# A two-layer graph and expert kernel: the last ranks two chunks earlier, the bias gathers ahead of the stores

**Profiler page.** One profiled execution on the slowest core, in us unless ns is written; L12 is line 12 of the kernel. 1 busy time (PEld: TensorE's weight loads), 2 busy tenths in 40 slices (PEclk: granted clock), 3 DMA queues, 4 the chain that ended last, 5 costly groups with the idle time before them and its releaser, 6 DMA issues.

```text
span 324.7 us, 7386 instructions
## 1 busy us (share of the span) xinstructions
PE 310.6 (96%) x2009; PEld 171.9 (53%) x2010; DVE 219.0 (67%) x823; ACT 200.2 (62%) x547; POOL 68.6 (21%) x67
## 2 busy tenths in 40 slices
PE   7999999999999999999999999999999999999991
PEld 3556666666666665677767773333333333333330
DVE  3999999999999994065556776466664444444440
ACT  3988797797797797653345454685535555555520
POOL 1210000000000000950000020016585444333322
PEclk9999999999999999999999999999999999999998
DMA  7950089600000000095051068605344223111110
GB/s 220 359 150 0 2 286 389 230 0 0 0 0 0 0 1 2 6 377 201 34 193 36 32 194 283 238 3 177 122 147 130 87 84 98 54 65 53 62 53 7
DMA packets 16922, 35.54 MB, mean 109 GB/s; under 512 B 1798, under 2 KB 2602, under 8 KB 16894
## 3 DMA queue, kind: packets, MB, share of 16 engines
q1 hardware_dynamic: 11694, 21.77, 19.2%
q0 software_dynamic: 3616, 10.61, 10.6%
q10 hardware_dynamic: 1584, 2.84, 2.3%
HBM read 30.01 MB, written 6.30 MB: 112 GB/s over the span
## 4 chain that ended last, share of the span: by engine, by line
PE 74%; DVE 8%; issue 3%; DMA 2%; POOL 1%; DVEq 0%; ACT 0%; POOLq 0%; ACTq 0%
PE bankA L1488 14%; PE bankA L1607 12%; PE bankB L1607 12%; PE bankA L1425 9%; PE bankB L1450 8%; PE bankC L1469 8%; DVE ring L915 3%; PE bankC L1645 2%; PE bankT L1598 2%; PE bankT L1515 1%; PE bankR L1408 1%; DMA w2x<-in_L_ffn_b,exp_row 1%; PE bankR L1523 1%; DMA mid<-node_rows,node_i 1%; PE bankA L1719 1%
## 5 line engine op out<-in xcount | busy, mean ns | idle before, releaser
L915 DVE TENSOR_SCALAR ring<-tabs,lists 128x280 bf16<-128x280 f16 x330 | 79.3, 284 | 1.1
L602 ACT ACTIVATE ring<-tabs,lane_half 128x128 bf16<-128x128 f16 x208 | 65.8, 394 | 0.1
L1488 PE MATMUL bankA<-beta,lhs 128*128 128x512 f32 x200 | 53.9, 408 | 0.0
L1425 PE MATMUL bankA<-ring 128*128 128x280 bf16 (+27 forms) x603 | 46.3, 228 | 0.7 <-DVE ring L915 0.6
L1607 PE MATMUL bankA<-w2x,part 128*64 x96 | 43.5, 593 | 0.8 <-DVE w2x L1175 0.8
L1609 PE MATMUL bankA<-w2x,part 128*64 128x512 f32 x96 | 43.5, 593 | 0.0
L1425 PEld LDWEIGHTS bankA<-ring 128*128 128x128 bf16 x603 | 40.2, 97 | 3.9 <-DVE ring L915 1.2
L1488 PEld LDWEIGHTS bankA<-beta,lhs 128*128 128x128 f32 x200 | 35.4, 189 | 6.6 <-issue 0.2
L753 ACT COPY w2x<-w_sb 128x2048 f32 x13 | 24.8, 1907 | 21.9 <-PE bankB L1609 16.1
L744 ACT ACTIVATE part<-bankC,b1T 128x64 f32<-128x64 f32 x96 | 21.2, 327 | 26.3 <-PE bankC L1645 25.4
L1450 PE MATMUL bankB<-w_graph,xT 128*128 128x512 f32 x80 | 37.0, 605 | 0.0
(11 more groups left out here) (234 smaller groups left out, 480.4 us busy)
## 6 DMA issues: line engine op xcount, KB each, us to landing
w_sb<-in_L_ffn_W SPq DMA_DIRECT2D x8, 1024.0 KB, 10.0
w2x<-in_L_ffn_W SPq DMA_DIRECT2D x8, 1024.0 KB, 11.7
node_rows<-w2x ACTq DMA_DIRECT2D x10, 257.0 KB, 3.2
w2x<-in_x SPq DMA_DIRECT2D x9, 256.0 KB, 7.5
w_graph<-in_L_gnn_wn SPq DMA_DIRECT2D x4, 256.0 KB, 5.1
w_graph<-in_L_gnn_wc SPq DMA_DIRECT2D x1, 1024.0 KB, 7.1
tabs<-tables POOLq DMA_DIRECT2D x1, 380.0 KB, 6.7
bias_b<-in_L_gnn_bias POOLq DMA_DIRECT2D x1, 256.0 KB, 5.5
```

The lines of the kernel that those rows point to most:

```text
L602: last = nc.scalar.activation(ring[:, r, 0:P], iota16[:, 0:P], ACT.Sign, scale=-1.0, bias=lane_half[:, bass.ds(i * TPC + r, 1)])
L915: last = V.tensor_scalar(ring[:, r, P:OH], iota16[:, :], key[:, bass.ds(i * TPC + r, 1)], 1.0 if r in on_act else 2.0, ALU.is_equal, ALU.mult)
L1425: last = mm(bankA[q][:, col:col + n], ring[:, r, 0:P], ring[:, r, P + k0:P + k0 + n], start=start, stop=True, skip_group_check=True)
L1488: last = mm(bankA[par][:, :], lhs[:, par, d, :], beta[:, a, d, :], start=(d, a) == first, stop=True, skip_group_check=True)
```

**Starting point.**

| | us |
|---|---|
| median of 3 runs | 325.65 (325.61 to 325.88) |
| the profiled execution | 326.67 |
| its span | 324.7 |
| TensorE busy (matmuls) | 310.6, 96% of the span |
| VectorE busy | 219.0, 67% |
| ScalarE busy | 200.2, 62% |
| GpSimd busy | 68.6, 21% |

**Computes.**

```python
def _L0_gnn_ref(x, wc, wn, bias, edge_index):
    alpha = x @ wc
    beta = x @ wn
    src, dst = (edge_index[0], edge_index[1])
    sums = jax.ops.segment_sum(beta[dst], src, num_segments=x.shape[0])
    counts = jax.ops.segment_sum(jnp.ones_like(src, dtype=beta.dtype), src, num_segments=x.shape[0])
    return alpha + sums / counts[:, None] + bias

def _L0_ffn_ref(xt, Wr, br, W1, b1, W2, b2):
    probs = jax.nn.softmax(xt @ Wr + br, axis=-1)
    G = jnp.max(probs, axis=-1)
    idx = jnp.argmax(probs, axis=-1)
    h1 = jax.nn.relu(jnp.einsum('nh,ehf->nef', xt, W1) + b1)
    eo = jnp.einsum('nef,efh->neh', h1, W2) + b2
    return G[:, None] * jnp.take_along_axis(eo, idx[:, None, None], axis=1)[:, 0, :]

x = x + _L0_gnn_ref(_layernorm(x), wc, wn, bias, edge_index)
x = x + _L0_ffn_ref(_layernorm(x), Wr, br, W1, b1, W2, b2)
```

**Modification.** Two edits. TensorE's last ranks are issued after the first chunk of `up(2)` rather than after its third; the transposes `h_turn(1)` stay after its second. In GpSimd's loop, the gather of b2 for round j + 2 is issued before the store of round j rather than after it; the gather of rows stays after the store.

```diff
                 for j in range(R1 + 2, R1 + LEAD):
                     gather_rows(j)
                 for j in range(R):
-                    store_result(j)
                     if j + 2 < R:
                         gather_b2(j + 2)
+                    store_result(j)
                     if j + R1 + LEAD < R:
                         gather_rows(j + R1 + LEAD)
...
-                up(2, 0, {1: lambda: h_turn(1), 2: last_ranks})
+                up(2, 0, {0: last_ranks, 1: lambda: h_turn(1)})
                 pe.wait_ge(s("w2_loaded"), 16 * NEXP)
                 down(0, 0, last_slots)
                 down(1, 1)
```

**Estimate beforehand.** The prediction took TensorE, 96% busy, to bound the rounds of the experts. Gaps of 0.55 + 0.75 = 1.30 us, with perhaps 0.1 to 0.3 us for pipelining, gave 325.65 - 1.45 = 324.2 us, range 323.5 to 325.0.

**After the run.** Change in run time: -0.48%.

The changed kernel took 324.17 us (median of 5 runs, 323.75 to 324.57) against 325.65 us before (over five runs 325.59 to 326.12): a ratio of 0.9952, 95% interval 0.9937 to 0.9967, which is 1.1 to 2.1 us less. The granted TensorE clock of the profiled executions was 0.996 of full speed before and 0.994 after, so a faster clock is no part of it.

What follows compares the result with a forecast made beforehand.

Steps and rivals of the forecast that it cites:

- two gaps of TensorE, each closed by one edit: Ahead of last_slots in down 0, 0.55 us for VectorE's slots; ahead of down 3, 0.75 us for its copy of W2.
- TensorE bounds this part, so only its gaps count: In the rounds of the experts TensorE is 96% busy, so only what shortens one of its few gaps counts.
- The ranks cost TensorE the same wherever they stand: Ranks issued two chunks earlier: their own cost on TensorE was claimed unchanged.
- What follows the slots keeps its distance: Behind last_slots, node numbers, row gathers and TensorE's next transposes all come earlier by the same 0.55 us.
- The copy of W2 for `down(3)` stood behind the bias of round 2, and this behind a store: Ahead of down 3: VectorE waited 3.06 us on the gather, issued at 231.03 though its buffer was free at 228.38.
- The gather lands soon enough: Round 2's bias gather, issued about 2.3 us earlier, lands near 232.4; W2's copy precedes TensorE's need, giving 0.75 us.
- Nothing repeats in later rounds: In later rounds the gather and the copy are ahead already, so no further gain was claimed there.
- The store of round 0 goes out some 0.6 us later and delays nothing: On GpSimd: the store's delay of some 0.6 us only delays a wait of round 2's result that has room.
- the way to a longer time: Late store of round 0 grows the gap before down 3 to some 2.2 us: about 326.4 us; slower 0.05.
- 0.55 + 0.75 and perhaps 0.1 to 0.3 us more for the pipelining that a gap breaks: Sum over TensorE's gaps ahead of last_slots and down 3: 1.30 us, plus the pipelining; 1.45 us was taken off.

**Why the prediction was right, and where its sum was small.**

The forecast was 324.2 us (range 323.5 to 325.0, faster 0.80), from two gaps of TensorE, each closed by one edit. Measured: 324.17 us against 325.65. **The main cause is that two waits of TensorE are gone, one of 0.55 us ahead of `last_slots` for VectorE's slots and one of 0.75 us ahead of `down(3)` for VectorE's copy of W2; what lay between the first and the last expert instruction became 1.71 us shorter.** With the ranks moved alone the kernel took 325.02 us against 325.59 (0.22% less), with the bias gathers moved alone 324.76 us (0.26% less), and 0.22 + 0.26 is the 0.48% of both together (some 0.1% of uncertainty on each). That the forecast and the median lie only 0.03 us apart is chance: the measured gain is known to within 0.5 us either way.

- *TensorE bounds this part, so only its gaps count: held.* Of VectorE's 2.98 us of waiting for the ranks 2.46 went (0.52 are left), but TensorE gained only 0.73 us by it: VectorE now waits 1.31 us for TensorE's next answer instead. With the ranks some 1.35 us later than in the changed kernel (VectorE started its chain at 211.86 rather than 210.51), the slots still came 0.3 us ahead of TensorE and no wait returned.
- *The ranks cost TensorE the same wherever they stand: held for this move, not for every one.* The first layer of round 2, `up(2)` with ranks and transposes in it, took 4.66 us before and after. With the ranks right behind the transposes it took 4.40 us.
- *What follows the slots keeps its distance: held.* The transposes of round 3 came 1.28 us earlier by the two traces, last_slots 1.27; the wait of 0.40 us ahead of them became 0.30.
- *The copy of W2 for `down(3)` stood behind the bias of round 2, and this behind a store: held.* GpSimd had waited 3.66 us at the store of round 0 and sent the gather at 231.03, although its buffer was free at 228.38. That fits what the Trainium skill states (PSUM — Partial Sum Buffer, Engine vs sequencer instructions), that GpSimd's queue is strictly first in, first out; the trace agrees, by these 2.65 us. After the change the gather went out at 227.37, 0.28 us after the buffer came free, its data was there at 231.32, and the copy ended 1.6 us before TensorE needed it.
- *The gather lands soon enough: held.* From issue to the add that waits for it took 231.03 to 234.72 = 3.69 us before and 227.37 to 231.32 = 3.95 us after. Counted as before the change, the add came at 232.60 (231.32 and the 1.28 us gained up to there); 232.4 had been forecast for the landing. The Trainium skill (DMA: Bandwidth & Descriptors, Anatomy of one DMA — SWDGE (gpsimd) path) gives about 2.0 us plus bytes over 436 GB/s for a DMA of this path, an estimate of 2.6 us for 128 rows of 2 KB; the traces show over 1 us more from the start of the issue, of which GpSimd's own instruction is 1.00 us, and the measured number decides.
- *Nothing repeats in later rounds: held.* With the gather ahead of the store in round 0 only, the kernel took 324.07 us, against 324.17 with all twelve gathers ahead.
- *The store of round 0 goes out some 0.6 us later and delays nothing: held.* It went out at 228.67; before, at 229.45, which less the 1.28 us gained up to there is 228.17. So it came 0.5 us late, and the result of round 2 (232.11) started right behind the add before it (231.32 + 0.75). So the way to a longer time, by which the late store would hold up round 2's result and the copy of W2, did not come.
- *0.55 + 0.75 and perhaps 0.1 to 0.3 us more for the pipelining that a gap breaks: too small.* The gaps gave 0.73 and 0.98 us by the traces, 1.71 in sum, so the last term is 0.41 and not the 0.15 in the sum. The idle time in a row counts from the modelled end of the matmul before, but consecutive pairs start 0.43 us apart while each lasts 0.59. Starts tell what a gap costs: ahead of `down(3)` they stood 237.93 - 236.58 = 1.35 us apart before and 0.43 after, 0.92 us in place of 0.75, and another 0.06 us came by the next `up`. The measured 1.48 us (interval 1.1 to 2.1) agrees with both sums.

The profiled spans differ by 2.9 us, 1.2 us more than 1.71. Of that 0.54 us lie ahead of the first expert transposes, where nothing was moved; they began at 195.6 to 195.9 us in the changed kernel and in all four variants of it, so that the profiled execution of before, with 196.12, was the late one. The other 0.65 us lie behind the issue of the last store: from there to the end of the span it was 5.9 us before and 5.2 after, 5.9 with the ranks moved alone, 5.6 with the early gather in round 0 only, and 5.3 and 5.5 in the other two kernels with every bias gather ahead of its store. That is one trace of each, and whether the order of gathers and stores bears on the end stays open; the kernel with the early gather in round 0 only was no slower for it.

**What to carry to other kernels.**

On the engine that sets the time, look for the few gaps, follow each back to the first instruction that merely stands behind something else in a queue, and move that one; how much idle time vanishes from the other engines says little (2.46 us of VectorE's wait were worth 0.73 us here). Issue what waits for an early event ahead of what waits for a late one on the same queue, and expect gain only in the rounds where the late arrival reaches the bottleneck: one gather of twelve here. Price a gap by the distance between starts, less the ordinary distance, rather than by the idle time in the row.

**What was not expected of the hardware.**

In this kernel small matmuls between two pairs of TensorE's long ones cost more than the time they stand there, and two insertions cost more than one. In the changed kernel pairs start 0.43 us apart, but where the eight small rank matmuls stand between them the starts are 210.40 - 209.58 = 0.82 us apart, 0.39 us more, though from the first of the eight to the next pair it is only 0.28 us:

```profile
209.58 0.59 PE L1607 MATMUL bankB<-w_sb,bias_b 128*64 x1
...
210.12 0.18 PE L1540 MATMUL bankA<-hot,trib 128*128 128x8 bf16 x1
...
210.40 0.64 PE L1607 MATMUL bankB<-w_sb,bias_b 128*64 x1
```

With ranks and transposes next to each other `up(2)` took 4.40 us, with a chunk of matmuls between them 4.66 us, for the same instructions. No run here tells what makes the difference.
